# Two routers rewritten with side-by-side products in quads of groups, and final row ids for a gather of 71 blocks

**Profile.** The page is one execution under the profiler, slowest core; times in us unless marked ns, Lnnn a source line. Parts: engine busy times, 40 slices in busy tenths (PEclk is TensorE's granted clock), DMA queues, the critical chain, the costliest instruction groups (busy, mean ns, idle before and its releaser), DMA issues. The chain is left out here.

```text
span 2723.1 us, 48920 instructions
## 1 busy us (share of the span) xinstructions
PE 2264.5 (83%) x11724; PEld 1830.0 (67%) x11724; DVE 2138.2 (79%) x4622; ACT 1706.0 (63%) x2947; POOL 912.7 (34%) x798
## 2 busy tenths in 40 slices
PE   3997988499999898789999985647777899999970
PEld 2995965377777698577898862225555677777750
DVE  7665964588888887888888889766676699999968
ACT  1552334488888744888888862413433588888865
POOL 0000000377777500000000004047777465666650
PEclk9997999799999999999999976868888899999985
DMA  3000000244445393000000002001111122222219
GB/s 144 0 0 1 0 19 0 83 121 121 121 119 121 95 214 96 0 8 0 1 1 1 0 0 70 0 28 50 51 52 50 47 83 80 78 79 81 83 58 370
DMA packets 139127, 172.05 MB, mean 63 GB/s; under 512 B 16364, under 2 KB 93432, under 8 KB 137912
## 3 DMA queue, kind: packets, MB, share of 16 engines
q1 hardware_dynamic: 117048, 126.70, 16.9%
q0 software_dynamic: 17408, 36.21, 3.9%
q10 hardware_dynamic: 4608, 8.39, 0.8%
HBM read 105.63 MB, written 65.60 MB: 63 GB/s over the span
## 5 line engine op out<-in xcount | busy, mean ns | idle before, releaser
L253 PE MATMUL bank<-t 128*128 128x512 f32 (+1 forms) x2232 | 906.2, 406 | 80.4 <-POOL t L1152 20.8
L255 PE MATMUL bank<-t 128*128 128x512 f32 (+1 forms) x2232 | 865.8, 388 | 0.0
L254 PE MATMUL bank<-t 128*128 128x512 f32 (+1 forms) x2232 | 864.9, 387 | 0.0
L253 PEld LDWEIGHTS bank<-t 128*128 128x128 f32 x2232 | 431.0, 193 | 200.1 <-issue 54.3
L255 PEld LDWEIGHTS bank<-t 128*128 128x128 f32 x2232 | 428.8, 192 | 83.9
L254 PEld LDWEIGHTS bank<-t 128*128 128x128 f32 x2232 | 431.6, 193 | 65.8
L2169 POOL DMA_INDIRECT outs_scratch<-t x288 | 292.8, 1017 | 214.1 <-DMA outs_scratch<-t 109.7
L1564 ACT ACTIVATE t<-bank,t 128x512 f32<-128x512 f32 (+1 forms) x504 | 292.8, 639 | 60.6 <-PE bank L255 39.1
L1934 POOL DMA_INDIRECT rows_scratch<-t x256 | 260.7, 1018 | 186.7 <-DVE t L1971 105.7
L1158 POOL TENSOR_TENSOR t<-t 128x512 fp32r<-128x512 f32 x192 | 261.8, 1370 | 112.6 <-ACT t L1112 112.6
L1152 POOL TENSOR_TENSOR t<-t 128x512 fp32r<-128x512 f32 x32 | 56.4, 1763 | 509.6 <-ACT t L1122 509.6
(11 more groups left out here) (258 smaller groups left out, 3938.9 us busy)
## 6 DMA issues: line engine op xcount, KB each, us to landing
t<-mask_scratch SPq DMA_DIRECT2D x192, 256.0 KB, 3.3
rows_scratch<-t SPq DMA_DIRECT2D x72, 264.0 KB, 5.1
t<-rows_scratch SPq DMA_DIRECT2D x72, 264.0 KB, 2.9
t<-outs_scratch SPq DMA_DIRECT2D x32, 512.0 KB, 10.2
X<-xT_dram SPq DMA_DIRECT2D x8, 1024.0 KB, 14.3
out_dram<-X ACTq DMA_DIRECT2D x32, 256.0 KB, 8.0
t<-ffn_dram SPq DMA_DIRECT2D x9, 512.0 KB, 3.5
outs_scratch<-t POOLq DMA_INDIRECT x288, 2.2
```

Of the source, the lines that this page charges most:

```text
L253: nc.tensor.matmul(dst, w_low, x_high, start=start, stop=False)
L254: nc.tensor.matmul(dst, w_high, x_low, start=False, stop=False)
L255: return nc.tensor.matmul(dst, w_high, x_high, start=False, stop=stop)
```

**Starting point.**

| what | value |
|---|---|
| median of 3 runs | 2723.55 us (2719.73 to 2725.95) |
| the profiled execution | 2725.19 us, span 2723.1 us |
| busy over the span | PE 83%, DVE 79%, ACT 63%, POOL 34% |
| granted TensorE clock, mean | 0.918 |
| router 0, first to last small product (L903) | 388.5 to 465.7 us |
| adding the old rows back (L1679) | 1608.3 to 1650.2 us |
| router 1, first wide product to last logits copy (L1808, L1754) | 1663.0 to 1745.3 us |
| shared expert, first to last indirect DMA (L1934) | 1801.1 to 2141.7 us |
| private experts, first to last indirect DMA (L2169) | 2174.9 to 2648.8 us |
| ScalarE copy of 128x512 out of PSUM (L2014) | 587 ns |
| VectorE subtraction of 128x512 (L1985) | 705 ns |

**Task.**

```python
# layer 2: router with a hidden layer, 6 experts, the best 2
rh = relu(features @ router_w1 + router_b1)            # 128 -> 64
expert_logits = softmax(rh @ router_w2 + router_b2)    # 64 -> 6
top_w, top_i = top_k(expert_logits, 2)
...
# layer 4: one shared expert and 8 private ones, the best 2
shared = gelu(x @ W1s + b1s) @ W2s + b2s
rw = softmax(x @ Wr)                                   # 128 -> 8
topw, topi = top_k(rw, 2)
topw = topw / sum(topw)
...
return shared + routed
```

**Patch.** Both routers are unrolled over the 32 groups and take four groups (a quad) at a time through the small products. In router 0 two groups' hidden layers are written to partitions 0 to 63 and 64 to 127 of one bank. The second product has its weights as the stationary operand, padded to 32 columns, two groups in one product; the logits are copied to SBUF and transposed back, four transposes a quad. In router 1 four groups' logits are written to partitions 0, 32, 64 and 96 of one bank and come back with four transposes. The expert weights are no longer split on GpSimd beside router 1: only the shared expert's are, on ScalarE and VectorE; the private ones are split in 16 halves within the shared stage. Rows carry their final place, so a second copy of each group's rows, with the place plus one, is made by ScalarE in the shared stage. The private stage no longer works out the ids on VectorE; GpSimd copies them. BLOCKS is 71 instead of 72.

```diff
-BLOCKS = 2 * TOKENS // BLOCK + E1
+BLOCKS = (2 * TOKENS + E1 * (BLOCK - 1)) // BLOCK
...
 # router 0, TensorE
-                        nc.tensor.matmul(psR[v][0:64, :], cst("rw1"), Y[:, cols(g)], start=True, stop=True)\
-                            .then_inc(r_done.sem, 1)
...
-                            last = nc.tensor.matmul(psL[v][:, b * E0:(b + 1) * E0], rh[0:64, v, b * P:(b + 1) * P],
-                                                    cst("rw2")[0:64, :], start=True, stop=True)
...
+                        for h in range(2):
+                            at = (2 * m + h) * W
+                            last = nc.tensor.matmul(psR[m % 2][h * 64:(h + 1) * 64, :], cst("rw1"), Y[:, at:at + W],
+                                                    start=True, stop=True)
...
+                        for m in range(2):
+                            last = nc.tensor.matmul(psL[q % 2][m * 32:(m + 1) * 32, :], rw2_pair,
+                                                    rh[:, (2 * q + m) % 4, :], start=True, stop=True)
...
+                            last = nc.tensor.transpose(psB[q % 2][:, b * 64:(b + 1) * 64],
+                                                       quad_logits[0:64, q % 2, b * P:(b + 1) * P], ident[0:64, 0:64])
...
 # adding the old rows back: ScalarE's copy of Y goes, transposes read Y, four banks
-                        nc.scalar.copy(hT[:, u, :], Y[:, cols(g)]).then_inc(h_ready.sem, 1)
...
+                        last = nc.tensor.transpose(psT[g % 4][:, b * P:(b + 1) * P], Y[:, at:at + P], ident)
...
 # router 1
-                    nc.gpsimd.tensor_copy(part[:, :, 0, :], full).then_inc(high_ready, 1)
-                    pool.wait_ge(high_ready, e + 1)
-                    nc.gpsimd.tensor_tensor(part[:, :, 1, :], full, part[:, :, 0, :].bitcast(F32), ALU.subtract)\
-                        .then_inc(low_ready, 1)
...
-                        nc.tensor.matmul(psR[v][0:E1, :], cst("wr"), xnT[:, v, :], start=True, stop=True)\
...
-                            last = nc.tensor.transpose(psL[v][:, b * E1:(b + 1) * E1], lT[0:E1, v, b * P:(b + 1) * P],
...
+                        for m in range(QUAD):
+                            last = nc.tensor.matmul(psL[q % 2][m * 32:(m + 1) * 32, :], wr_wide,
+                                                    xnT[:, (q * QUAD + m) % (2 * QUAD), :], start=True, stop=True)
...
+                            last = nc.tensor.transpose(psB[q % 2][:, b * P:(b + 1) * P],
+                                                       quad_logits[:, q % 2, b * P:(b + 1) * P], ident)
...
 # shared stage
+                with sp.Fori(0, 2 * E1) as h:
+                    sp.wait_ge(wlow_ready.sem, wlow_ready.done(h - 1))
+                    sp.dma_start(raw, ffn1[:, 0:E1 * EW].rearrange("p (h c) -> p h c", c=FK * D)[:, bass.ds(h, 1), :])\
+                        .then_inc(raw_loaded, 16)
...
-                                                     xa[v][:, b, :], None).then_inc(scattered[v], 16)
+                                                     xa[v][k][:, b, :], None).then_inc(scattered[v], 16)
...
+                def second_rows(g, v):
+                    act.wait_ge(xa_ready.sem, xa_ready.done(g))
+                    act.wait_ge(rows_sent.sem, rows_sent.done(g - 2))
+                    nc.scalar.copy(xa[v][1][:, :, 0:D], xa[v][0][:, :, 0:D]).then_inc(xb_ready.sem, 1)
+
+                def split_high(h):
+                    act.wait_ge(raw_loaded, h * 16 + 16)
+                    nc.scalar.copy(halves[:, bass.ds(h, 1), 0, :], raw).then_inc(whigh_ready.sem, 1)
...
 # private stage
+                    nc.gpsimd.tensor_copy(id_out[u], row_ids[:, bass.ds(n, 1), :]).then_inc(ids_out, 1)
...
-                    send(u, 0)
+                    for j in range(NQ - 1):
+                        send(u, j)
                     if at != 0:
                         arrived(q if u else q - 1, 1 - u)
-                    for j in range(1, NQ):
-                        send(u, j)
+                    send(u, NQ - 1)
...
-                        if k == 0 and at != 0:
-                            shift_ids(*before)
-                        if k == 1 and at != 0:
-                            pass_ids(*before)
-                            if at is None or at + 1 <= LAST:
-                                keep_ids(before[0] + 1, before[1])
+                        if k == 1 and at != 0 and (at is None or at + 1 <= LAST):
+                            keep_ids(q + u, 1 - u)
```

More of the change, by code:

```diff
@@ L143, in build @@
         ids_sb = sb("ids_sb", [P, B + 2 * NQ], I32)
+        router = sb("router", [P, 72])
+        rw2_pair, wr_wide, rb1_pair = router[:, 0:32], router[:, 32:64], router[:, 64:65]
         NT = sb("NT", [P, 2, B])
@@ L303, in _ @@
                     sp.dma_start(X[:, i * n:(i + 1) * n], xT[:, i * n:(i + 1) * n]).then_inc(s_x[i], 16)
+                sp.wait_ge(pads_cleared, 1)
+                (rw2, _), (rb1, _), (wr, _) = (SMALL_AT[v] for v in ("rw2", "rb1", "wr"))
+                for h in range(2):
+                    half = slice(h * 64, (h + 1) * 64)
+                    sp.dma_start(rw2_pair[half, h * 16:h * 16 + E0], small[0:64, rw2:rw2 + E0]).then_inc(s_router, 16)
+                    sp.dma_start(router[half, 64:66], small[0:64, rb1:rb1 + 2]).then_inc(s_router, 16)
+                sp.dma_start(wr_wide[:, 0:E1], small[:, wr:wr + E1]).then_inc(s_router, 16)
             @block.vector
@@ L321, in _ @@
                 nc.vector.memset(logeps, LOG_EPS)
+                nc.vector.memset(router[:, :], 0.0).then_inc(pads_cleared, 1)
                 link(nc.vector.tensor_copy(sd, sd_int))
@@ L826, in build @@
         xn = take(2, W)
-        rh = take(2, W)
+        rh = take(4, W)
+        quad_logits = take(2, W)
         with nc.Block() as block:
[L831 to L838, removed]
+            xn_ready = sem("d_xn_ready")
+            t_done = sem("d_t_done")
+            xnT_ready = sem("d_xnT_ready")
+            r_done = sem("d_r_done")
+            rh_ready = sem("d_rh_ready")
+            l_done = sem("d_l_done")
+            l_kept = sem("d_l_kept")
+            back_done = sem("d_back_done")
+            l_used = sem("d_l_used")
+            psT, psR, psL, psB = banks[0:2], banks[2:4], banks[4:6], banks[6:8]
             @block.sync
@@ L843, in _, with quad_at, pair_at @@
                 sp.dma_start(consts0, ffn0[:, 3 * E0 * D:FFN0_COLS]).then_inc(s_ffn0, 16)
+            def quad_at(t, lag):
+                n = t - lag
+                return n // QUAD if n >= 0 and n % QUAD == 0 and n // QUAD < QUADS else None
+            def pair_at(t, lag):
+                n = t - lag
+                return n // 2 if n >= 0 and n % 2 == 0 and n // 2 < G // 2 else None
+            TURNS = G + 14
             @block.vector
             def _(dve):
-                for s in (xn_ready, l_used):
-                    s.open(dve)
@@ L849, in _ @@
[L849 to L861, removed]
@@ L863, in _ @@
-                over_groups(dve, body, ahead=4, behind=1)
+                bias = cst("rb2").unsqueeze(1).unsqueeze(1).broadcast_to([P, QUAD, NB, E0])
+                for t in range(TURNS):
+                    if t < G:
+                        if t >= 2:
+                            dve.wait_ge(t_done, t - 1)
+                        normalise(xn[:, t % 2, :], t).then_inc(xn_ready, 1)
+                    q = quad_at(t, 13)
+                    if q is not None:
+                        dve.wait_ge(back_done, q + 1)
+                        nc.vector.tensor_tensor(
+                            logits0[:, q * QUAD * NB:(q + 1) * QUAD * NB, :].rearrange("p (s b) e -> p s b e", b=NB),
+                            psB[q % 2][:, 0:NB * 64].rearrange("p (b s c) -> p s b c", b=NB, c=16)[:, :, :, 0:E0],
+                            bias, ALU.add).then_inc(l_used, 1)
@@ L865, in _ @@
             @block.scalar
             def _(act):
[L867 to L880, removed]
@@ L882, in _ @@
-                over_groups(act, body, ahead=4, behind=1)
+                act.wait_ge(s_router, 16 * 5)
+                for t in range(TURNS):
+                    g = t - 2
+                    if 0 <= g < G:
+                        act.wait_ge(t_done, g + 1)
+                        nc.scalar.copy(Y[:, g * W:(g + 1) * W], psT[g % 2][:, :]).then_inc(xnT_ready, 1)
+                    m = pair_at(t, 6)
+                    if m is not None:
+                        act.wait_ge(r_done, m + 1)
+                        if m >= 4:
+                            act.wait_ge(l_done, (m - 4) // 2 + 1)
+                        nc.scalar.activation(rh[:, m % 4, :], psR[m % 2][:, :], ACT.Relu, bias=rb1_pair)\
+                            .then_inc(rh_ready, 1)
+                    q = quad_at(t, 11)
+                    if q is not None:
+                        act.wait_ge(l_done, q + 1)
+                        if q >= 2:
+                            act.wait_ge(back_done, q - 1)
```

(196 more changed lines are left out.)

149 lines of the change are left out of this document (56 added, 93 removed).

**Forecast.** The prediction took TensorE to bound router 0 and the last stage, VectorE the old-rows stage, GpSimd the shared stage. Terms: 20 + 38 + 2 + 7 - 4 = 63 us less, 2661 us, between 2636 and 2690.

**Effect.** Faster: a run takes 3.2% less time than it did.

| | before | after |
|---|---|---|
| median | 2721.64 us (4 runs) | 2636.68 us (4 runs, 2633.4 to 2644.06) |
| profiled execution | 2725.19 us, span 2723.1 us | 2644.06 us, span 2642.3 us |

The ratio is 0.9682, 95% interval 0.9669 to 0.9696: 85 us less by the medians. The profiled execution of the kernel after was the slowest of its four, so the spans differ by 80.8 us only.

The account below looks back on a forecast made before the run.

Parts of the forecast that it names:

- Router 0: First router, bound by TensorE: a group falls from 2.55 to 1.9 us, 20 us less; 10 without overlap, 30 with full.
- Router 1: Second router: 30 us less from splits leaving, plus 24 groups at 0.3 us less each, about 38 us less.
- Old rows: Stage adding the old rows back: bound by VectorE, so 2 us less.
- One block less: Last stage: the 72nd block goes, 6.6 us less, entered as 7 in the sum.
- the id arithmetic taken off VectorE: Last stage: taking this work off VectorE gives nothing, as TensorE is the limit.
- Shared stage and its start: Shared stage, limited by GpSimd: splits and second copy fit beside it; 4 us more for later start and second wait.
- The way to slower: Shared stage: second copy behind ScalarE's other work starts GpSimd 2.5 us late per group, 80 us, 2741 us; slower 0.04.

**Why the prediction was right in its direction and too small in its size.**

The main cause of the gain is that small products which write different partitions of one bank run at the same time on TensorE. Four f32 products of 32 columns, each 512 wide, took 1.00 us side by side; one alone takes 0.98 us. With the same instructions but a full-width transpose between the products, the kernel took 2682.68 us instead of 2636.68, and 2646.61 us with the products as neighbours again in the middle of the transposes. These are 46 us by the one comparison and 36 by the other, and an estimated 6 of either are transposes that cost more when products stand between them. So the overlap carries some 30 to 40 of the 85 us. The second cause is that GpSimd's splits of the expert weights no longer stop VectorE in router 1: with them put back the kernel took 2662.43 us, 25.8 us more. What is left is mainly the small records that went out of router 0 (14 to 17 us in that stage) and one block of rows (5.8 us); neither was tested by a run of its own.

The forecast was 63 us less, 2661 us; the medians gave 85, 2636.68 us, at the very edge of the range I had given. Point by point:

- **Router 0, forecast 20 us, measured 36.1.** This is the step that failed. I took the overlap as partial (20 us, with 10 and 30 us as its ends), and I had priced the pieces wrongly as well: 0.85 us each for a group's four transposes, its product and its eight small records. The 0.21 us a transpose behind this is the equal share of a record in a block of the private stage (6.64 us / 32), and no equal share gives the price of a product. The timelines have 0.59 us for four transposes, 0.96 to 1.00 for a product and 0.99 for the eight small records. With full overlap a group after is 0.59 + 1.01 / 2 + 0.98 / 4 + 0.39 / 4 = 1.44 us, 1.11 less than the 2.55 before, 35.5 us over 32 groups. Keeping the products apart gave back 22.5 of the 36.1 us; the other 13.6 (some 3 more, if the dearer transposes of that run are taken off) I put down to the small records, which even without overlap cost more (0.99 us) than the half product and the small transposes that took their place (0.49 + 0.10 us); this is read from the timelines and not tested apart from the unrolling.
- **Router 1, forecast 38 us, measured 44.9.** The two causes were the right ones, and both were mis-sized, in opposite ways. For the splits I had 30 us more for the first 8 groups, until 1700 us. The stage starts at 1663 us, so these are 37 us, and 8 x 1.9 = 15 us of them were needed anyway: the sum should have given 22. Moved away alone in the kernel before, the splits were worth 19.7 us in this stage. For the rate I had 1.9 to 1.6 us a group; it became 1.1, with VectorE busy for 9.83 of 10 us, so that TensorE is no longer the limit there. With the splits gone, the rest of the change took the stage from 75.4 to 50.2 us, and 22.0 of these 25.2 us came back when the products were kept apart. Put back into the faster router, the splits cost 25.8 us in the stage and not 19.7: the few groups that pass beside them would otherwise need only 1.1 us each now, instead of 1.9. For some six groups that is an estimated 5 of the 6 us.
- **Which engine stopped which.** The trace before had shown VectorE busy all the time with 8 instructions in 10 us. Put back, the splits made VectorE's 128x128 normalising instruction take 1699 ns in the mean instead of 339, one of it for each GpSimd instruction. The clock of 0.50 was not the cause: in the kernel after the stage starts at 0.50 without the splits (1620 to 1630 us) and is at 1.00 ten microseconds later, and with the splits back it stays at 0.50 until they end while TensorE waits for VectorE.
- **Old rows, 2 us: 1.8. One block less, 6.6 us: 5.8.** Both sizes came out. For the first this was partly luck: VectorE is the limit, as forecast, and its 32 additions take 41.7 us from first to last start after and 41.9 before; the gain is that the first one comes 3.5 us after the stage ahead instead of 5.1, for which the forecast had no term. TensorE was busy for 99.8% of the time in the second, and the id arithmetic taken off VectorE in the private stage gave nothing, as forecast: 482 matmul records in 100 us before and after.
- **Shared stage and its start, forecast 4 us more, 6.4 in the two profiled executions.** The limit stayed with GpSimd at 1.32 us an issue. Of this, 3.0 us lie between the logits and the first scatter. From the first clear of the row buffers to the first scatter it is 5.2 us instead of 3.3, with four clears of 0.5 us instead of two: 1.9 us. Another 1.4 us are the counting sort's f32 products, which take 6.55 us to VectorE's first copy instead of 5.16, with the granted clock at 0.50 for the first 5 us of them (1689 to 1694 us) and in the kernel before at 0.51 for some 3 us. The experiments had 5.4 to 6.0 us there, so this part varies from run to run. The rest of the way is 0.2 us shorter. The 3.4 us inside the stage are not in the other runs with the same code (345.3 and 345.6 us against 346.5 before), so I count them as spread.
- **The way to slower**, a second copy of the rows that comes late and holds up GpSimd, did not happen: the copy takes 0.62 us, GpSimd was never seen waiting for it, and the stage is within 4 us of before.

The Trainium skill bears on both causes. "TensorE: Matmul & The Clock Gate", Part 3, says that matmuls whose outputs start at different multiples of 32 partitions run at the same time, and has a factor of 2.38 for three of them. The trace agrees that they overlap and shows more of it than that factor: 4 x 0.98 / 1.00 = 3.9 for four f32 products and 2 x 1.00 / 1.01 = 2.0 for two of 64 columns. The measured factor decides here. "SBUF — State Buffer", Who interferes with whom, says that VectorE and GpSimd contend for one shared pair of ports when VectorE's instruction is in a two-port mode, which `tensor_scalar` can enter, or has two inputs in SBUF, and that the one that comes second waits for the other's whole instruction. The trace agrees: the `tensor_scalar` of 0.34 us took 2.50 us beside GpSimd's 2.34 and 1.06 beside its 1.05. With only the splits moved to ScalarE and VectorE, in the kernel before, the shared stage that took them in lasted 346.7 us instead of 346.5.

What stays open: with the products as neighbours again inside the transposes the kernel is 9.9 us slower than the kernel after, and this was not divided between the later signal and other effects of the order. It is also untested whether narrow products that write the same partitions would overlap as neighbours.

**What to carry to other kernels.**

When a stage is full of TensorE and its products have few output columns, write them to different 32-partition strips of one bank and issue them directly after each other: the first costs the time, the others almost nothing, and a transpose of full width between them ends the overlap. Price such pieces by the distance of their starts in the timeline, not by a mean over records of another stage. Before giving a side job to an idle GpSimd, look at what VectorE does at that time: beside the splits it was busy all the time and did 8 instructions in 10 us instead of 36.

**What the runs showed of the hardware that I had not expected.**

- The overlap is complete even for f32 products, which are two records each: eight records of four products start and end within 1.06 us, and one product alone has nearly the same length, 1.03 to 1.05.
- Turn by turn: VectorE's instruction of 0.34 us took 1.06 us beside a GpSimd instruction of 1.05 us and 2.50 us beside one of 2.34 us.
- Two transposes between products cost 0.37 us, four in a run 0.59 us.
- In the stage that adds the old rows, TensorE does nothing but transposes. In the kernel after it was busy there for 15.5 of 20 us at a granted clock of 0.56, and for 7.8 of the next 10 us at 0.50 (0.50 is 1.2 GHz and 1.00 is 2.4); in the ten microseconds before the stage it was 1.00. A window of it:

```profile
1580.00:1600.00 20.00, 15.52 (x60) 9.85 (x58) 20.00 (x74) 0.00 (x0) 0.00 (x0) 0.56 0.01 1
```

VectorE is busy for all 20 us there, so that the low clock costs nothing in this stage; but router 1 begins at 0.50 behind it.
